# Index columns copied ahead, and GpSimd's written-out gathers turned into engine loops

### What is the reference?

```python
# second layer
msgs = x[src]
summed = segment_sum(msgs, dst, num_segments=n)
deg = segment_sum(ones_like(src), dst, num_segments=n)
agg = summed / maximum(deg, 1.0)[:, None]
h = agg @ W_l + x @ W_r + b
...
# fourth layer, edges and self loops
def _gcn_conv(x, src, dst, norm, W, b, n_nodes):
    h = x @ W.T
    msg = h[src] * norm[:, None]
    out = segment_sum(msg, dst, num_segments=n_nodes)
    return out + b
h = relu(_gcn_conv(x, src, dst, norm, W1, b1, n))
h = relu(_gcn_conv(h, src, dst, norm, W2, b2, n))
h = _gcn_conv(h, src, dst, norm, W3, b3, n)
return softmax(h, axis=1)
```

### What does the change do?

GpSimd's part of the four stages becomes an engine loop of two iterations a turn. An indirect DMA in a loop takes its index column from a fixed tile, so before each iteration's gathers a copy on GpSimd moves that iteration's eight columns from k.pos into one of two tiles `cols` (for output's scatters from k.put into `ways`). In mean and the convolutions the copy for the next iteration stands between the two halves of the present one, behind a wait until the gathers that last read that tile have landed. In output each copy stands right before its gathers or scatters, and GpSimd waits for it at once. A semaphore `passed`, which nobody waits for, is raised once a half. The order and number of gathers and scatters stay as they were. Stage setup also makes the tiles and semaphores; the two convolutions' edits are alike, and the first is shown.

```diff
--- before.py
+++ after.py
@@ -1188,16 +1188,41 @@
     return not isinstance(q, int) or q >= 2
 
 
-def gather_rows(nc, pool, k, table, slot, landed, got, bound, q):
-
-    w = q % 2
-    for b in range(2):
-        pool.wait_ge(landed[w][b], ring_count(q, w, 16))
-        for t in range(CT):
-            c = (2 * q + b) * CT + t
-            nc.gpsimd.indirect_dma_start(out=slot(w, b, t), out_offset=None, in_=table,
-                                         in_offset=bass.IndirectOffsetOnAxis(ap=k.pos[:, c:c + 1], axis=0),
-                                         bounds_check=bound, oob_is_err=False).then_inc(got[w][b], 16)
+def stage_columns(nc, cols, w, columns, staged, q):
+
+    nc.gpsimd.tensor_copy(cols[w][:, :], columns[:, bass.ds(2 * CT * q, 2 * CT)]).then_inc(staged, 1)
+
+
+def gather_rows(nc, pool, cols, passed, table, slot, landed, got, bound, q, w, b):
+
+    pool.wait_ge(landed[w][b], ring_count(q, w, 16))
+    pool.sem_inc(passed, 1)
+    for t in range(CT):
+        c = b * CT + t
+        nc.gpsimd.indirect_dma_start(out=slot(w, b, t), out_offset=None, in_=table,
+                                     in_offset=bass.IndirectOffsetOnAxis(ap=cols[w][:, c:c + 1], axis=0),
+                                     bounds_check=bound, oob_is_err=False).then_inc(got[w][b], 16)
+
+
+def gather_loop(nc, pool, k, cols, staged, passed, table, slot, landed, got, bound):
+
+    def step(q, w, more=True):
+        pool.wait_ge(staged, q + 1)
+        gather_rows(nc, pool, cols, passed, table, slot, landed, got, bound, q, w, 0)
+        if more:
+            if not isinstance(q, int) or q >= 1:
+                for b in range(2):
+                    pool.wait_ge(got[1 - w][b], ring_count(q - 1, 1 - w, 16 * CT))
+            stage_columns(nc, cols, 1 - w, k.pos, staged, q + 1)
+        gather_rows(nc, pool, cols, passed, table, slot, landed, got, bound, q, w, 1)
+
+    stage_columns(nc, cols, 0, k.pos, staged, 0)
+    step(0, 0)
+    with pool.Fori(0, ITERS // 2 - 1) as j:
+        step(2 * j + 1, 1)
+        step(2 * j + 2, 0)
+    step(ITERS - 2, 1)
+    step(ITERS - 1, 0, more=False)
 
 
 def dense_rows(ap, c):
@@ -1540,14 +1565,15 @@
         zero = g.sb("zero", [P, P + 1])
         landed, got, d1_in, agg_out = ([g.pair(f"{n}{w}_") for w in range(2)]
                                        for n in ("landed", "got", "d1_in", "agg_out"))
+        cols = pairs("cols", [P, 2 * CT], I32); staged = g.sem("staged"); passed = g.sem("passed")
         e = {n: g.sem(n) for n in ("starts", "turned", "summed", "back", "mean", "masked", "gram")}
         with nc.Block() as block:
 
             @block.gpsimd
             def _(pool):
                 bound = pool.to_reg(EP - 1)
-                for q in range(ITERS):
-                    gather_rows(nc, pool, k, k.d1, lambda w, b, t: W[w][b][:, t * C:t * C + C], landed, got, bound, q)
+                gather_loop(nc, pool, k, cols, staged, passed, k.d1, lambda w, b, t: W[w][b][:, t * C:t * C + C],
+                            landed, got, bound)
 
             @block.sync
             def _(sp):
@@ -2318,14 +2344,15 @@
         pD = [g.ps(f"pD{b}", [P, CT * H]) for b in range(2)]
         landed, got, own_in = ([g.pair(f"{n}{w}_") for w in range(2)] for n in ("landed", "got", "own_in"))
         hs_out = g.pair("hs_out"); hd_out = g.pair("hd_out")
+        cols = pairs("cols", [P, 2 * CT], I32); staged = g.sem("staged"); passed = g.sem("passed")
         e = {n: g.sem(n) for n in ("starts", "turned", "flat", "product_s", "summed", "product_d", "relu_s", "done_d")}
         with nc.Block() as block:
 
             @block.gpsimd
             def _(pool):
                 bound = pool.to_reg(EP - 1)
-                for q in range(ITERS):
-                    gather_rows(nc, pool, k, k.d3, lambda w, b, t: ends(W[w][b])[:, t, 0, :], landed, got, bound, q)
+                gather_loop(nc, pool, k, cols, staged, passed, k.d3, lambda w, b, t: ends(W[w][b])[:, t, 0, :],
+                            landed, got, bound)
 
             @block.sync
             def _(sp):
...
@@ -2620,6 +2648,8 @@
         Q = pairs("Q", [P, CT * C])
         st = pairs("st", [P, 5, CT])
         twice = g.sb("twice", [P, C])
+        cols = pairs("cols", [P, 2 * CT], I32); ways = pairs("ways", [P, 2 * CT], I32)
+        staged = g.sem("staged"); sent = g.sem("sent"); passed = g.sem("passed")
         pA = [g.ps(f"pA{b}", [P, CE]) for b in range(2)]
         pO = [g.ps(f"pO{b}", [P, CT * C]) for b in range(2)]
         landed, got, own_in, scattered = ([g.pair(f"{n}{w}_") for w in range(2)]
@@ -2632,26 +2662,44 @@
             def _(pool):
                 in_tables, in_out = pool.to_reg(EP - 1), pool.to_reg(N - 1)
 
-                def gather(q):
-                    gather_rows(nc, pool, k, k.d5, lambda w, b, t: ends(W[w][b])[:, t, 0, :], landed, got, in_tables, q)
-
-                def scatter(q):
-                    w = q % 2
+                slot = lambda w, b, t: ends(W[w][b])[:, t, 0, :]
+
+                def gather(q, w):
+                    if not isinstance(q, int) or q >= 2:
+                        for b in range(2):
+                            pool.wait_ge(got[w][b], ring_count(q - 2, w, 16 * CT))
+                    stage_columns(nc, cols, w, k.pos, staged, q)
+                    pool.wait_ge(staged, q + 1)
+                    for b in range(2):
+                        gather_rows(nc, pool, cols, passed, k.d5, slot, landed, got, in_tables, q, w, b)
+
+                def scatter(q, w):
+                    if not isinstance(q, int) or q >= 2:
+                        for b in range(2):
+                            pool.wait_ge(scattered[w][b], ring_count(q - 2, w, 16 * CT))
+                    stage_columns(nc, ways, w, k.put, sent, q)
+                    pool.wait_ge(sent, q + 1)
                     for b in range(2):
                         pool.wait_ge(e["norm"], last_of(q, b))
+                        pool.sem_inc(passed, 1)
                         for t in range(CT):
-                            c = (2 * q + b) * CT + t
+                            c = b * CT + t
                             nc.gpsimd.indirect_dma_start(
-                                out=out, out_offset=bass.IndirectOffsetOnAxis(ap=k.put[:, c:c + 1], axis=0),
+                                out=out, out_offset=bass.IndirectOffsetOnAxis(ap=ways[w][:, c:c + 1], axis=0),
                                 in_=F[w][b][:, t * C:(t + 1) * C], in_offset=None,
                                 bounds_check=in_out, oob_is_err=False).then_inc(scattered[w][b], 16)
 
-                gather(0)
-                gather(1)
-                for q in range(ITERS):
-                    if q + 2 < ITERS:
-                        gather(q + 2)
-                    scatter(q)
+                gather(0, 0)
+                gather(1, 1)
+                with pool.Fori(0, ITERS // 2 - 1) as j:
+                    gather(2 * j + 2, 0)
+                    scatter(2 * j, 0)
+                    gather(2 * j + 3, 1)
+                    scatter(2 * j + 1, 1)
+                gather(ITERS - 1, 0)
+                scatter(ITERS - 3, 0)
+                scatter(ITERS - 2, 1)
+                scatter(ITERS - 1, 0)
                 for b in range(2):
                     pool.wait_ge(scattered[0][b], 16 * CT * (ITERS // 2 + 1))
                     pool.wait_ge(scattered[1][b], 16 * CT * (ITERS // 2))
```

More of the change, by code:

```diff
@@ L2473, in _ @@
                 bound = pool.to_reg(EP - 1)
-                for q in range(ITERS):
-                    gather_rows(nc, pool, k, k.d4, lambda w, b, t: W[w][b][:, t * H:t * H + H], landed, got, bound, q)
+                gather_loop(nc, pool, k, cols, staged, passed, k.d4, lambda w, b, t: W[w][b][:, t * H:t * H + H],
+                            landed, got, bound)
             @block.sync
```

### What does the profiler show before the change?

How to read it: one execution, slowest core, us unless ns; L and a number is a source line. 1 busy time by engine, 2 the same in 40 slices (tenths; PEclk the granted TensorE clock), 3 DMA queues, 4 the chain that set the end, 5 groups by cost and what they waited for, 6 DMA issues and landing times. The chain is left out here.

```text
span 4210.3 us, 54313 instructions
## 1 busy us (share of the span) xinstructions
PE 2741.8 (65%) x13512; PEld 1921.2 (46%) x13512; DVE 2588.4 (61%) x4778; ACT 1647.6 (39%) x3810; POOL 2236.2 (53%) x2199
## 2 busy tenths in 40 slices
PE   3667941333333566886999999968879788733332
PEld 3666620222222455665555555536667555432222
DVE  5887522888888443665899998976623333343333
ACT  2444231333333000665888888851112133311111
POOL 3777776888886675000774000000077676577777
PEclk9777555666666566887999999977756699955555
DMA  4887111222222333556532223214455555422221
GB/s 117 215 222 214 47 45 44 54 58 59 59 60 50 75 78 71 124 129 137 144 104 93 98 96 105 96 46 87 91 136 152 139 138 136 116 58 52 53 52 32
DMA packets 901942, 408.53 MB, mean 97 GB/s; under 512 B 644319, under 2 KB 824021, under 8 KB 901856
## 3 DMA queue, kind: packets, MB, share of 16 engines
q1 hardware_dynamic: 837868, 379.90, 34.5%
q0 software_dynamic: 64000, 27.78, 3.5%
HBM read 256.36 MB, written 182.59 MB: 104 GB/s over the span
## 5 line engine op out<-in xcount | busy, mean ns | idle before, releaser
L1198 POOL DMA_INDIRECT g_W<-d,pos x400 | 422.2, 1055 | 959.3 <-DMA g_W<-s 843.8
L890 POOL DMA_INDIRECT at_W<-in_x,at_idx x400 | 505.5, 1264 | 127.9 <-issue 126.6
L2844 POOL DMA_INDIRECT rows<-d,pos x200 | 209.1, 1045 | 404.1 <-DMA rows<-s 341.9
L950 PE MATMUL at_pA<-ident,at_W 128*128 128x128 f32 x200 | 55.7, 434 | 459.1 <-DMA at_W<-in_x,at_idx 412.9
L2697 PE MATMUL ou_pA<-ident,ou_W 128*128 128x128 f32 x200 | 55.1, 431 | 347.8 <-DMA ou_W<-d,pos 346.2
L482 POOL DMA_INDIRECT where<-mg_stage_v,mg_stage_i x200 | 233.7, 1168 | 71.8 <-issue 55.7
L1198 POOL DMA_INDIRECT me_W<-d,pos x200 | 206.1, 1030 | 99.8 <-issue 60.7
L950 PEld LDWEIGHTS at_pA<-ident,at_W 128*128 128x128 f32 x200 | 35.8, 217 | 472.2 <-DMA at_W<-in_x,at_idx 384.4
L1198 POOL DMA_INDIRECT ou_W<-d,pos x200 | 202.5, 1012 | 89.1 <-issue 60.6
L497 POOL DMA_INDIRECT mg_stage_v<-where,mg_stage_i x200 | 208.3, 1041 | 71.8 <-issue 55.0
L2758 DVE TENSOR_TENSOR_SCAN ou_T<-same,ou_T,ou_pA 64x512 f32<-64x512 f32 (+1 forms) x50 | 63.6, 1272 | 280.3 <-PE ou_pA L2697 274.9
(11 more groups left out here) (455 smaller groups left out, 8419.8 us busy)
## 6 DMA issues: line engine op xcount, KB each, us to landing
de_X<-x SPq DMA_DIRECT2D x98, 256.0 KB
out<-de_O SPq DMA_DIRECT2D x98, 256.0 KB
mg_x<-in_x SPq DMA_DIRECT2D x97, 256.0 KB
x<-mg_z SPq DMA_DIRECT2D x97, 256.0 KB
x1T<-mg_zt SPq DMA_DIRECT2D x97, 256.0 KB, 5.7
de_XF<-x1T SPq DMA_DIRECT2D x97, 256.0 KB
at_V<-mlp SPq DMA_DIRECT2D x100, 128.0 KB
s<-g_HS SPq DMA_DIRECT2D x50, 256.0 KB
```

The source lines that it names most:

```text
L890: gp.indirect_dma_start(out=W[w][b][:, (2 * t + h) * C:(2 * t + h + 1) * C], out_offset=None, in_=a["x"], in_offset=bass.IndirectOffsetOnAxis(
L950: i = t.transpose(pA[b][:, n * P:n * P + P], W[w][b][:, n * P:n * P + P], k.ident[:, :])
L1198: nc.gpsimd.indirect_dma_start(out=slot(w, b, t), out_offset=None, in_=table, in_offset=bass.IndirectOffsetOnAxis(ap=k.pos[:, c:c + 1], ax ...
L2844: nc.gpsimd.indirect_dma_start(out=k.rows[:, c * C:c * C + C], out_offset=None, in_=k.d2, in_offset=bass.IndirectOffsetOnAxis(ap=k.pos[:, ...
```

### How fast was the old version?

| | before |
|---|---|
| median of 3 runs | 4194.23 us (4191.31 to 4212.07) |
| profiled execution, its own time | 4212.09 us |
| span of the profiled execution | 4210.3 us |
| GpSimd (POOL) busy | 2236.2 us, 53% |
| VectorE (DVE) busy | 2588.4 us, 61% |
| TensorE (PE) busy | 2741.8 us, 65% |
| ScalarE (ACT) busy | 1647.6 us, 39% |
| DMA queues that move data, share of 16 engines | hardware_dynamic 34.5%, software_dynamic 3.5% |

### Did it help?

Change in run time: +1.8%.

| | before | changed |
|---|---|---|
| median of 10 runs | 4194.85 us (4187.88 to 4214.51) | 4279.94 us (4247.78 to 4290.38) |
| ratio to before, 95% interval | | 1.0185 [1.0159, 1.0211] |
| profiled execution, its own time | 4212.09 us | 4262.58 us |
| span of the profiled execution | 4210.3 us | 4260.8 us |
| GpSimd busy | 2236.2 us | 2269.3 us |

The account below looks back on a forecast made before the run. The prediction took GpSimd itself to bound all four changed stages. Copies add 14 us in mean and the convolutions and 23 to 36 us in output, +37 to +50 us in sum: forecast 4236 us, range 4208 to 4262.

Parts of the forecast that it names:

- GpSimd bounds the stages, so what is put between two DMAs lengthens them: All four changed stages: GpSimd itself is the bound, hardly any idle goes to late transfers; anything inserted lengthens them one for one.
- A loop doesn't change the DMA's gap: The 0.30 us idle before a gather or scatter stays in a loop, as in the attention stage, already a loop.
- Mean and the convolutions, 14 us: In these three stages nobody waits for the 75 copies; each costs its own 0.18 us, 14 us in all.
- Output, 23 to 36 us: In output 50 copies are waited for at once, at 0.46 to 0.72 us a pair, adding 23 to 36 us.
- The low price: Output: 0.46 us per awaited copy, from attention's 0.58 us idle, less the usual 0.30 us and with the copy.
- The high price: Output: 0.72 us per awaited copy, from the first loops' 0.84 us idle, less 0.30 us and with the copy.
- The range: Whole kernel: 4208 to 4262 us around a forecast of 4236 us; slower by over 0.5% had chance 0.67.
- The way to the other side, a cost of the written-out stream that would go with it: Gathers' 30 us above 1.00 us means vanish, 125 copies cost 23 us: about 4187 us; faster by over 0.5%, chance 0.13.

### Why was the prediction wrong: right way, a term too small?

The main cause of the slowdown: in output GpSimd waits at once for each copy of index columns that it has just issued, and that lengthens a stage which GpSimd alone bounds from 522.9 to 570.8 us, by 48 us. With these copies moved an iteration ahead, loops and all, the kernel took 4209.03 us instead of 4264.57 us (4202.22 us before, on the same chip); with output alone put back it took 4204.22 us.

- **GpSimd bounds the stages, so what is put between two DMAs lengthens them: held in output.** There 49 x (0.20 + 0.93 - 0.30) = 41 us of new time between DMAs came out as 48 us of stage. In the second convolution it held only in part. The forecast had hardly any idle time go to late transfers, but even before, GpSimd waited there in 18 of 25 iterations for the rows that SyncE loads (1.8 to 3.1 us each time, 36.9 us in all with one short wait).
- **A loop doesn't change the DMA's gap: held.** It is 0.30 us as before, and with the loops written out again, but all copies kept, the kernel still took 4256.76 us. The Trainium skill, Advanced Engine Details and Errata, section Control Flow Timing, gives about 108 ns for a compare-and-branch; for the 44 turns of the four loops that makes an estimate of 5 us. The changed kernel's trace doesn't show such a cost: in mean the gap between the DMAs on either side of a turn's end is 0.30 to 0.31 us in all 11 cases, as elsewhere.
- **Mean and the convolutions, 14 us: held in size, in part by luck.** The two traces of the changed kernel give +16.5 and +9.9 us for the three, the three other traces with these copies +7 to +17 us, and with output put back the kernel was 0.24% above before, 10 us, with an interval from -1 to 21 us. But a copy was priced at 0.18 us each. The usual one adds 0.07 us, since it runs in the gap that the next DMA has anyway. A few took 0.6 to 1.2 us instead of 0.2 (in the first of the two traces 11 of the 72 between two DMAs, eight of them in the first convolution), and with them the copies add 11.6 us. Why these were slow was not tried. One of them:

```profile
3085.01 1.16 POOL L1193 COPY g_cols<-pos 128x8 int32 x1
3086.33 1.03 POOL L1202 DMA_INDIRECT g_W<-d,g_cols  x1 [0.16 <-POOL g_cols L1193]
```

- **Output, 23 to 36 us: this step failed.** The way was right, the price too low: an awaited copy was put at 0.46 to 0.72 us; it is 0.20 + 0.93 - 0.30 = 0.83 us, 41 us for the 49 that the trace counts. The low price was misread from the attention stage: the 0.58 us there is the idle time behind the fourth of four copies, but by the code the DMA waits for the second. The same place in the changed kernel's trace:

```profile
1214.24 0.19 POOL L883 COPY at_idx<-src 128x4 int32 x1
1214.37 0.18 POOL L884 COPY at_idx<-dst 128x4 int32 x1
1214.49 0.18 POOL L883 COPY at_idx<-src 128x4 int32 x1
1214.61 0.18 POOL L884 COPY at_idx<-dst 128x4 int32 x1
1215.36 1.02 POOL L890 DMA_INDIRECT at_W<-in_x,at_idx  x1 [0.57 <-issue]
```

  The second copy ends at 1214.55 and the DMA starts at 1215.36, 0.81 us later: two more copies had hidden a part of the wait. The high price came from the program's first loops, where GpSimd idles 0.84 us behind the copy that it waits for; that was the right reading, and output's 0.93 us is a little more. Besides, four gaps of 1.6 us (1.3 us too long, 5 us) and 2 us of longer DMAs came in output, which the forecast didn't have, and make up its 48 us.
- **The range.** With output's 48 us in its place the sum is 14 + 48 = 62 us, 4256 us, which is still inside the forecast range (4208 to 4262). It is the difference of the medians in the later set of runs, beside the experiments (4264.57 and 4202.22 us); in the first set they lie 85 us apart (4279.94 and 4194.85 us), and that is outside. The intervals of the two sets' ratios overlap (67 to 89 us and 40 to 85 us). The two traces of the changed kernel put 64 and 58 us down to the four stages, and the other 21 us of the first set have no place in a trace. Parts that the change leaves alone differ by as much from one execution to the next: GpSimd's DMAs of the attention stage take 632 to 656 us in the six traces, 656 in that of before. The longer executions of a kernel also have a lower mean granted clock of TensorE: of the 19 of the kernel before, the shortest took 4171.68 us at 0.740 of full speed, the longest 4219.01 us at 0.729. Where the clock was 0.729 for both kernels, they lie 57 us apart (4211.15 and 4219.01 us before, 4270.25 and 4273.14 us changed). So the 21 us may go with the clock; no run shows which is the cause.
- **The way to the other side, a cost of the written-out stream that would go with it: didn't come.** The gathers' means stayed at 1058, 1031 and 1013 ns (1055, 1030 and 1012 before).

The Trainium skill, GPSIMD Engine Reference, section Instruction dispatch, says that an instruction's completion gates what waits on its semaphore and doesn't hold back the next GpSimd instruction. These traces agree: 0.17 us from a copy's end to the next DMA when that DMA doesn't wait for it, 0.93 us when it does.

### What carries over to other kernels?

Where one engine issues work back to back, an instruction that it doesn't wait for can run in a gap that is there anyway (0.07 us here, as a rule), and the same instruction with a wait behind it costs its full round trip (0.83 us): stage an iteration ahead, and test each wait for whether it is on what was issued last. Before a wait is priced from another place in the trace, find out which instruction that place waits for; idle time behind the last of several isn't the wait for the first. Turning a written-out sequence into a loop cost little and brought no time here: what decided was where the staging copies stood.

### What did the runs show that was not expected?

GpSimd's wait for its own copy of 8 columns takes 0.93 us in the loop and 0.88 us with constants, over four times the copy's 0.20 us. And in output, about every 126 us, one gap before a DMA takes 1.6 us instead of 0.30:

```profile
3842.29 1.06 POOL L1202 DMA_INDIRECT ou_W<-d,ou_cols  x1 [0.93 <-POOL ou_cols L1193]
3844.95 1.01 POOL L1202 DMA_INDIRECT ou_W<-d,ou_cols  x1 [1.60 <-issue]
3846.27 1.00 POOL L1202 DMA_INDIRECT ou_W<-d,ou_cols  x1 [0.30 <-issue]
```

There are four such gaps in both traces of the changed kernel and four with the loops written out, but none before or with the copies an iteration ahead. So in output they come with the awaited copies and not with the loop. An awaited copy isn't needed for a gap like that, though: the second convolution, where GpSimd waits for no copy that it has just issued, has one of 2.01 us in the changed kernel's traces, with the loops written out and with output put back, and none before or with output's copies an iteration ahead:

```profile
3519.93 1.00 POOL L1202 DMA_INDIRECT g_W<-d,g_cols  x1 [2.01 <-issue]
```

What makes these gaps stays open.
